# A fused AdaLN block with gated attention and routed experts: the order of work on every engine, one Newton step and the warming matmuls changed

## What was changed

It reorders work on all engines and changes some operations. On VectorE the first layer norm is issued ahead of betas and gate columns, bias is evicted by VectorE in place of ScalarE, the scaling of q and k goes ahead of the dots, and the sign and size of the gates (mod_sizes) are a step apart from mod_gates. The reciprocal root takes two steps in place of three, the second of a higher order, from another starting constant. The lower halves of q and k, and weight splits, are interleaved, and the maximum (largest) is split from the rest of the choice. On GpSimd the scatters are cut into smaller groups, some of them behind the powers of the next batch. TensorE waits for expert weights and table later, and starts each operand by its own transpose. The warming matmuls of the start are 2, 4, 14, 4 and 4 in place of 4, 16, 8 and 4. In the last batch's routing, turn, logit and rank stand a slot later, and the choice is a slot behind the maximum.

```diff
@@ -32,7 +32,7 @@
 NORM_EPS = 1e-12
-RSQRT_MAGIC = 0x5F3759DF
+RSQRT_MAGIC = 0x5F823B26
...
@@ -56,7 +56,7 @@
     STEPS = QUADS * TT
-    HEAT_START = (4, 16, 8, 4)
+    HEAT_START = (2, 4, 14, 4, 4)
     QKV_STEPS = ((2, 3, 4, 5), (0, 1, 3, 4), (0, 1, 3, 4))
...
@@ -66,9 +66,9 @@
     TURN_W_STEPS = (0, 15, 13, 8)
-    HEAT_STEPS = ((8, 9, 12, 13, 15), (6, 8, 12, 13), (6, 8, 12, 14), (2, 3, 6, 8, 10, 11, 12, 13, 14, 15))
-    LAST_CENTER, LAST_NORM, LAST_TURN, LAST_LOGIT, LAST_RANK = 0, 1, 2, 3, 5
-    MODS_FIRST = 4
+    HEAT_STEPS = ((8, 9, 12, 13, 15), (6, 8, 12, 13), (6, 8, 10, 12, 14), (2, 3, 6, 8, 10, 11, 12, 13, 14, 15))
+    LAST_CENTER, LAST_NORM, LAST_TURN, LAST_LOGIT, LAST_RANK = 0, 1, 3, 4, 6
+    MODS_FIRST = 3
     SPAIRS = 3
...
@@ -329,7 +331,7 @@
         def by_scalar(key):
-            return key[0] in ("q", "gate", "mod", "bias", "weight") or key in (("h", 0), *(("qkv", 0, tt) for tt in range(TT)))
+            return key[0] in ("q", "gate", "mod", "weight") or key in (("h", 0), *(("qkv", 0, tt) for tt in range(TT)))
...
@@ -409,12 +411,12 @@
             sp.dma_start(xin[:, 0], xs[:, 0]).then_inc(s_x[0], 16)
-            sp.dma_start(wqk[:, 0:D], w_q).then_inc(s_wqkv, 16)
-            sp.dma_start(wqk[:, D:2 * D], w_k).then_inc(s_wqkv, 16)
-            sp.dma_start(wv[:], w_v).then_inc(s_wqkv, 16)
+            sp.dma_start(wqk[:, 0:D], w_q).then_inc(s_wqk, 16)
+            sp.dma_start(wqk[:, D:2 * D], w_k).then_inc(s_wqk, 16)
             with nc.allow_non_contiguous_dma(reason="small column loads"):
...
                 sp.dma_start(bet[:], beta.rearrange("(d a) -> d a", a=1)).then_inc(s_affine, 16)
+            sp.dma_start(wv[:], w_v).then_inc(s_wv, 16)
             for b in range(1, B):
...
@@ -618,21 +620,22 @@
-            def store_rows(b, picks):
+            def store_rows(b, r0, r1):
                 pool.wait_ge(w_ready, b + 1)
                 pool.wait_ge(addr_ready, b + 1)
-                for k in picks:
-                    for tt in range(TT):
-                        n = TT * b + tt
-                        pool.indirect_dma_start(xrows, bass.IndirectOffsetOnAxis(ap=addr[:, k, n:n + 1], axis=0),
-                                                h2x[:, b % 2, k, tt], None).then_inc(x_stored[b], 16)
+                for r in range(r0, r1):
+                    k, tt = r // TT, r % TT
+                    n = TT * b + tt
+                    pool.indirect_dma_start(xrows, bass.IndirectOffsetOnAxis(ap=addr[:, k, n:n + 1], axis=0),
+                                            h2x[:, b % 2, k, tt], None).then_inc(x_stored[b], 16)
...
-            pool.wait_ge(s_wqkv, 48)
+            norm(0, 0)
+            pool.wait_ge(s_wqk, 32)
             gate_products()
-            norm(0, 0)
+            pool.wait_ge(s_wv, 16)
             value_columns()
...
@@ -642,20 +645,20 @@
             squares(1, 0)
+            pool.wait_ge(mod_ready, 1)
+            pool.wait_ge(s_bo, 16)
+            g.tensor_tensor(gab[:], mod[:, :, 2], bo[:].unsqueeze(1).to_broadcast([P, B, D]),
+                            ALU.mult).then_inc(gab_ready, 1)
             squares(1, 1)
...
             unit_qk(1)
-            pool.wait_ge(mod_ready, 1)
-            pool.wait_ge(s_bo, 16)
-            g.tensor_tensor(gab[:], mod[:, :, 2], bo[:].unsqueeze(1).to_broadcast([P, B, D]),
-                            ALU.mult).then_inc(gab_ready, 1)
             gated(1)
+            weights(2)
+            pool.wait_ge(gab_ready, 1)
+            residual(0)
             norm(2, 0)
             norm(2, 1)
-            pool.wait_ge(gab_ready, 1)
-            residual(0)
-            weights(2)
             weights(3)
...
@@ -665,33 +668,36 @@
             weights(5)
-            gated(2)
-            norm(3, 0)
-            norm(3, 1)
             residual(1)
             weights(6)
+            norm(3, 0)
+            gated(2)
+            norm(3, 1)
             weights(7)
-            store_rows(0, (0,))
+            store_rows(0, 0, 2)
             squares(3, 0)
...
             second_rows(1)
+            store_rows(0, 2, 4)
             unit_qk(3)
             weights(9)
+            residual(2)
+            weights(10)
+            store_rows(0, 4, 5)
             gated(3)
-            store_rows(0, (1,))
-            residual(2)
-            store_rows(1, range(TOP))
-            weights(10)
+            store_rows(0, 5, 8)
             weights(11)
+            store_rows(1, 0, 4)
...
             weights(12)
+            store_rows(1, 4, 8)
             weights(13)
-            store_rows(2, range(TOP))
+            store_rows(2, 0, 8)
             weights(14)
...
@@ -765,26 +771,23 @@
-            copy_mods(0, 2)
+            copy_mods(0, MODS_FIRST)
             act.wait_ge(s_affine, 32)
...
             a.activation(wscaled, wproj[:, 0:QKG], ACT.Copy, scale=gam[:, 0:1]).then_inc(wscaled_ready, 1)
-            r = full("bias")
-            a.activation(bias[:], r[:, 0:QKG], ACT.Copy).then_inc(ring_free_act, 1)
+            r = full("h", 0)
+            a.activation(hT.rearrange("p t d -> p (t d)"), r[:], ACT.Copy).then_inc(ring_free_act, 1)
             r = full("weight")
             a.activation(wproj[:, 0:QKG], r[:, 0:QKG], ACT.Copy).then_inc(ring_free_act, 1)
-            copy_mods(2, MODS_FIRST)
-            r = full("h", 0)
-            a.activation(hT.rearrange("p t d -> p (t d)"), r[:], ACT.Copy).then_inc(ring_free_act, 1)
             for tt in range(TT):
...
             copy_mods(MODS_FIRST, 2 * B)
-            gates(0)
             turned_qk(0, 0)
             turned_qk(0, 1)
+            gates(0)
             operand(0, 0)
...
@@ -954,14 +959,16 @@
                                 ALU.mult, ALU.add)
-                link(v.tensor_scalar(ss[:], ss[:], -0.5, None, ALU.mult))
-                for it in range(3):
-                    link(v.tensor_tensor(yt[:], yr[:], yr[:], ALU.mult))
-                    link(v.tensor_tensor(yt[:], yt[:], ss[:], ALU.mult))
-                    last = v.scalar_tensor_tensor(yr[:], yt[:], 1.5, yr[:], ALU.add, ALU.mult)
-                    if it < 2:
-                        link(last)
+                link(v.tensor_scalar(ss[:], ss[:], -2.0 / 9.0, None, ALU.mult))
+                link(v.tensor_tensor(yt[:], yr[:], yr[:], ALU.mult))
+                link(v.tensor_tensor(yt[:], yt[:], ss[:], ALU.mult))
+                link(v.scalar_tensor_tensor(yr[:], yt[:], 1.5, yr[:], ALU.add, ALU.mult))
+                link(v.tensor_tensor(yt[:], yr[:], yr[:], ALU.mult))
+                link(v.tensor_tensor(yt[:], yt[:], ss[:], ALU.mult))
+                link(v.scalar_tensor_tensor(yt[:], yt[:], 5.0 / 3.0, yt[:], ALU.add, ALU.mult))
+                last = v.scalar_tensor_tensor(yr[:], yt[:], 1.25, yr[:], ALU.add, ALU.mult)
                 last.then_inc(rn_ready, 1)
...
@@ -973,13 +980,11 @@
-            def prep_lo(b):
-                for a, name in enumerate(("qT", "kT")):
-                    dve.wait_ge(hi_ready, 2 * b + a + 1)
-                    r = full(name, b)
-                    v.tensor_tensor(qkT_lo[:, a], r[:], qkT_hi[:, a].bitcast(F32), ALU.subtract
-                                    ).then_inc(ring_free, 1)
+            def prep_lo(b, a):
+                dve.wait_ge(hi_ready, 2 * b + a + 1)
+                r = full(("qT", "kT")[a], b)
+                v.tensor_tensor(qkT_lo[:, a], r[:], qkT_hi[:, a].bitcast(F32), ALU.subtract).then_inc(ring_free, 1)
...
@@ -1012,7 +1017,8 @@
                 r = full("k", b, i)
-                v.tensor_copy(KA[:, i], r[:]).then_inc(ring_free, 1)
+                v.tensor_copy(KA[:, i, 0:P], r[:, 0:P]).then_inc(first_keys_ready, 1)
+                v.tensor_copy(KA[:, i, P:TT * P], r[:, P:TT * P]).then_inc(ring_free, 1)
...
@@ -1173,26 +1183,30 @@
             norms_stats(0)
+            norms_center(0)
+            norms_h(0)
             dve.wait_ge(s_affine, 32)
...
             gate_columns()
-            norms_center(0)
-            norms_h(0)
             norms_h_stats(0)
+            r = full("bias")
+            v.tensor_copy(bias[:], r[:, 0:QKG]).then_inc(ring_free, 1)
             dve.wait_ge(s_x[1], 16)
             raw_stats(xin[:, 1], st)
+            dve.wait_ge(*freed("bias"))
             for tt in range(TT):
...
             prep_rn(0)
-            prep_dots(0)
             rn = yr[:].rearrange("p (t g) -> p t g", t=TT)
...
                     [P, TT, HEADS, HD]), ALU.mult).then_inc(qn_ready, 1)
+            prep_dots(0)
             moments(st, mv, ve, var_ready)
+            prep_lo(0, 0)
+            prep_lo(0, 1)
             prep_gates(0)
-            prep_lo(0)
             prep_operands(0, 0)
...
@@ -1203,8 +1217,11 @@
             dve.wait_ge(consts_ready, 1)
+            sign, size = fT[:].rearrange("p (b d) -> p b d", d=D), h2T[:]
             prep_qkv(1, 0)
+            mod_sizes(0, sign, size)
             prep_qkv(1, 1)
+            mod_gates(0, sign, size)
             prep_qkv(1, 2)
...
```

(61 more changed lines are left out.)

## The program it belongs to

```python
# x (4, 512, 128); 16 heads of 8; 8 experts, F = 344, the best 2 of 8 for each token
h = layernorm(x) * (1 + ca) + sa                     # ca, sa, ... from silu(c) @ wmod
n = layernorm(h) * gamma + beta
q, k = l2_normalize(n @ w_q), l2_normalize(n @ w_k)  # by head
v = h @ w_v
res = 0.5 + 0.5 * tanh((q @ k.T - 0.27) * 15)
res = res * gate_q(q)[..., :, None] * gate_k(k)[..., None, :]
x = x + ga * ((res @ v) @ w_o + b_o)
h = layernorm(x) * (1 + cb) + sb
w, idx = top_k(h @ Ws + bs, 2); w = softmax(w)
x = x + gb * sum_over_chosen_e(w * (silu(h @ Wg[e]) * (h @ Wu[e])) @ Wd[e])
```

## Where the time went without the edit

| | |
|---|---|
| median of 3 runs (range) | 291.47 us (290.98 to 295.14) |
| profiled execution, time / span | 291.03 us / 289.3 us |
| busy share PE, DVE, ACT, POOL | 84%, 64%, 63%, 48% |
| tanh on ScalarE (L800) | 128 times, 1043 ns, from 29.3 to 176.4 us |
| idle of ScalarE before tanh, waiting for scores | 17.5 us |
| granted clock, mean | 0.955 |

### Its profile

How to read it: one execution, slowest core, us unless ns; L and a number is a source line. 1 busy time by engine, 2 the same in 40 slices (tenths; PEclk the granted TensorE clock), 3 DMA queues, 4 the chain that set the end, 5 groups by cost and what they waited for, 6 DMA issues and landing times.

```text
span 289.3 us, 6015 instructions
## 1 busy us (share of the span) xinstructions
PE 241.9 (84%) x1654; PEld 140.0 (48%) x1665; DVE 186.3 (64%) x643; ACT 181.8 (63%) x305; POOL 137.7 (48%) x183
## 2 busy tenths in 40 slices
PE   2897998799999879999995995798999999999500
PEld 1453332233334213333331321798899999999400
DVE  6687849787896697966542771677845454545146
ACT  2552889698898957887986994334545454545100
POOL 6304544516343267346875176133777444444500
PEclk9999999799999999997999999799999999999855
DMA  4330346033443345003534211221324322110183
GB/s 121 126 99 19 93 103 168 3 92 101 124 124 86 95 105 146 24 24 94 148 94 105 67 49 40 64 69 55 103 79 117 97 69 68 48 36 29 45 313 122
DMA packets 25687, 25.79 MB, mean 89 GB/s; under 512 B 6152, under 2 KB 18504, under 8 KB 25656
## 3 DMA queue, kind: packets, MB, share of 16 engines
q1 hardware_dynamic: 21704, 19.62, 25.0%
q0 software_dynamic: 2272, 4.72, 5.1%
q10 hardware_dynamic: 1680, 1.07, 1.2%
HBM read 10.75 MB, written 6.78 MB: 61 GB/s over the span
## 4 chain that ended last, share of the span: by engine, by line
PE 40%; DVE 26%; issue 12%; POOL 11%; DMA 6%; ACT 2%; SPq 1%; DVEq 0%; POOLq 0%; ACTq 0%
PE S L1569 8%; POOL xrows L627 6%; PE AV L1556 3%; PE AV L1426 3%; PE S L1537 3%; PE R L1368 3%; PE R L1556 3%; PE S L1538 2%; PE S L1539 2%; PE S L1540 2%; PE S L1542 2%; DMA bet<-in_L_attn_beta 2%; PE S L1541 2%; DVE h2x L1050 2%; PE R L1358 2%
## 5 line engine op out<-in xcount | busy, mean ns | idle before, releaser
L800 ACT ACTIVATE tanh<-S 128x1024 f32<-128x1024 f32 x128 | 121.5, 1043 | 17.6 <-PE S L1413 17.5
L1426 PE MATMUL AV<-tanh,gvz 128*32 128x512 f32 x512 | 71.4, 619 | 4.5 <-POOL wul L552 1.8
L704 POOL DMA_INDIRECT yrows<-proj,qkT x39 | 37.3, 957 | 34.9 <-DVE proj L1332 31.1
L826 ACT ACTIVATE sg<-S 128x344 f32<-128x344 f32 x39 | 17.8, 457 | 43.0 <-PE S L1542 43.0
L1413 PEld LDWEIGHTS S<-QA,KA 32*128 32x128 f32 x256 | 13.9, 184 | 57.9 <-ACT tanh L800 35.2
L1323 DVE SCALAR_TENSOR_TENSOR hid<-sg,qkT,S 128x344 f32<-128x344 f32 x39 | 22.3, 572 | 29.9 <-ACT sg L826 29.5
L627 POOL DMA_INDIRECT xrows<-h2x,addr x32 | 31.5, 984 | 14.0 <-issue 8.8
L1413 PE MATMUL S<-QA,KA 32*128 32x512 f32 x256 | 35.8, 501 | 1.8 <-ACT tanh L800 0.9
L1569 PE MATMUL S<-wd,hidT 128*128 (+1 forms) x234 | 32.6, 275 | 0.0
L1569 PEld LDWEIGHTS S<-wd,hidT 128*128 128x128 f32 (+1 forms) x234 | 29.2, 191 | 0.2 <-issue 0.2
L1426 PEld LDWEIGHTS AV<-tanh,gvz 128*32 128x32 f32 x512 | 11.0, 109 | 19.8 <-issue 9.9
(11 more groups left out here) (232 smaller groups left out, 455.9 us busy)
## 6 DMA issues: line engine op xcount, KB each, us to landing
QA<-qkT SPq DMA_DIRECT2D x60, 64.0 KB, 2.1
KA<-qkT SPq DMA_DIRECT2D x60, 64.0 KB, 2.1
qkT<-xrows SPq DMA_DIRECT2D x39, 66.0 KB, 1.8
wraw<-in_L_ffn_Wg SPq DMA_DIRECT2D x8, 172.0 KB, 3.1
wraw<-in_L_ffn_Wu SPq DMA_DIRECT2D x8, 172.0 KB, 2.3
xin<-in_L_attn_x SPq DMA_DIRECT2D x4, 256.0 KB, 6.0
wd<-in_L_ffn_Wd SPq DMA_DIRECT2D x8, 128.0 KB
room<-yrows SPq DMA_DIRECT2D x4, 256.0 KB, 4.6
```

Source lines behind the costliest of these rows:

```text
L704: pool.indirect_dma_start(yrows, bass.IndirectOffsetOnAxis(ap=xg.bitcast(I32)[:, j % XRING, D:D + 1], axis=0), yv[:, j % YRING], None).the ...
L800: a.activation(tanh[:, n % 4], S[:, n % SPAIRS], ACT.Tanh, bias=-THRESHOLD * SHARPNESS, scale=SHARPNESS).then_inc(tanh_ready, 1)
L1426: last = mm(AV[32 * lane:32 * lane + 32, :], gvz[:, kt, i, lane], tanh[:, n % 4, lane % 2], start=s == 0, stop=s == STEPS - 1)
```

## Expected

The prediction took ScalarE's 128 tanh to bound the kernel up to about 176 us and TensorE from 190 us. Its terms, 2.0 + 3.5 + 0.5 + 1.0 = 7.0 us off 291.5, gave 284.5 us, range 280.5 to 288.5.

## Measured

Change in run time: -3.9%.

The kernel after takes 281.39 us (median of 4 runs, 279.38 to 282.68) against 292.4 us before in the same comparison: a ratio of 0.9607 with a 95% interval of 0.9509 to 0.9704, 11 us less. The profiled execution of after took 282.68 us, the slowest of its four, and that of before 291.03 us, so the two traces show 8.4 us of it (spans 289.3 and 280.9 us).

A forecast was written before the change was run, and what follows sets the result against it.

The forecast's parts named there:

- the start: Ahead of the first tanh: norm not waiting for beta, shorter Newton root, dots behind scaling, fewer warming matmuls; 2.0 us saved.
- the hand-over: From the last tanh to the experts, where ScalarE idled 4.20 us: the third batch's scatters start earlier; 0.5 us saved.
- the experts: Expert stage: choosing in one slot left TensorE idle 0.72 us; choosing in two slots saves about 1 us.
- The middle: ScalarE's waits of 2.69 us (turned keys of batch 1) and 2.71 us (at 157 us): 3.5 of 5.4 us saved.
- A boundary can take some back: Reason for counting only 3.5 of ScalarE's 5.4 us of waits: a batch boundary may lose part of the gain.
- The power behind twelve scatters: GpSimd's norm power, queued behind twelve scatters: VectorE waited 5.48 us for it, so ScalarE idled 2.71 us at 157 us.
- The way to slower: Less warming work lowers the clock; score and value matmuls take up to twice as long through batch 0: about 298 us; slower 0.04.

## Afterwards

### Why the prediction came true, and where its terms were off

**The outcome.** 284.5 us were predicted, in a range of 280.5 to 288.5 and with 0.64 for faster by over 2%; 281.39 us were measured, inside the range and 11 us below before, against 7.0 us forecast. The main cause is what the prediction took as its largest term, late pieces of work that stopped ScalarE between two batches: three moves that make them earlier (the gates' arithmetic of VectorE in two earlier parts, a norm power of GpSimd ahead of the gated values, the scatters in smaller groups with four of them behind a power), put alone into the kernel before, gave 285.82 us and a ratio of 0.975 (0.9692 to 0.9808), 7.7 of the 11 us. That the sum came out near is in part luck. In the two traces the start kept 0.9 us where the sum had 2.0, the boundaries between batches less the loss behind them gave 6.9 where it had 3.5, the hand-over lost 0.5 where it had a gain of 0.5, and the experts gave 0.8 where it had 1.0. A boundary that was not counted made up for the start and the hand-over.

**The start, 2.0 us, was over-sized for what it was to be worth.** The sum took what is saved ahead of the first tanh as gain of the whole. The first tanh came 2.59 us earlier, but eight steps later, at the first batch's eighth step, only 0.87 us were left. 1.1 us of the loss is the gates' arithmetic, now in VectorE's way there: with it put back that step started at 42.86 us in place of 43.98, and it started at 43.95 us in another trace with the arithmetic early, both with the granted clock at 1.00 from 26 to 32 us. The clock takes none of it that shows: it was 0.75 and 0.68 there in the trace of after, and the step came no later (43.98 against 43.95 us). The other 0.6 us of the loss stay open.

**The middle, 3.5 us, missed a whole boundary.** The sum held two waits of ScalarE, 2.69 and 2.71 us, and took 3.5 of their 5.4 us. Those two boundaries gave 2.7 and 2.6 us by the traces. The third, from batch 1 to 2, gave 2.6 us more, and 4.0 us when the fall of the clock that only the trace of after has there is taken out (1.4 us). It stood in no term, because ScalarE's waits there are short ones in a row (0.85, 0.71, 2.18, 0.57, 0.40 and 1.16 us, 5.9 in all) and not one long one. TensorE's rows show their causes. 1.24 us ahead of the rank, behind the late power, was gone when that power alone was moved ahead. 0.71 us was gone with the scatters alone spread: a small operation of VectorE had lasted 1.71 us, until GpSimd's squares ended, and then took 0.17. The third wait, 1.73 us, was 1.46 us with the three moves and 0.39 to 0.40 us in the full change. The larger part of that step is the cast of the addresses, which lasted 1.30 us until GpSimd's sum ended (1.29 with the three moves) and took 0.17 us in the full change, where GpSimd has made that sum earlier; the smaller is one weight split in place of two on VectorE, 0.32 us in place of 0.58. Neither was run alone. "A boundary can take some back" was right too: 1.1 us was lost between the last batch's eighth step and the last tanh.

**The power behind twelve scatters** was the right mechanism. With the scatters alone spread the wait of 2.71 us fell to 0.41 and the stretch from the third batch to the fourth took 34.30 us in place of 37.89, or of 36.5 if the fall of the clock there is taken out in full. But four scatters put back in front of it cost nothing in the whole (279.46 us): a power 3.7 us late made a wait of 1.01 us, one 5.4 us late a wait of 2.71, so about 3 us of lateness are free. And the four scatters behind the power have a price of their own. GpSimd then works while VectorE chooses experts, one operation of 0.19 us took 1.62 us, the rank came late, and 1.1 us was lost.

**One move alone lost at the next wait what it won at its boundary, in its one trace.** The fourth batch's power alone took 1.8 us off its boundary in the kernel before (39.36 to about 37.5 us without the fall of the clock). The kernel took 291.66 us, a ratio of 0.9954 (0.9915 to 0.9993), which leaves between 0.2 and 2.5 us. In its trace GpSimd's queue of scatters released the next power at 152.70 us, as before at 152.87, though the loop came 1.2 us earlier, and ScalarE's wait there grew from 2.71 to 5.24 us. The times are too wide to say that the gains of single moves do not add up. In the full change, which leaves slack around it, the same power cost only 0.4 us when moved back. The earlier sum on GpSimd, the shorter root and the interleaved weight splits were not put into the kernel before alone.

**The hand-over, 0.5 us, brought nothing.** Its wait went from 4.20 to 4.46 us. The prediction took it that the scatters would gain more than the loop; the first of the third batch's eight started 7.64 us earlier (158.24 against 165.88 us), after a lead of 8.81 us at the last batch's eighth step, as the choice ahead of the scatters was slowed, and the last tanh ended 7.72 us earlier. The later wait for weights and table gained no visible time: the lead was 7.72 us at the last tanh and 7.25 us at the first silu.

**The experts, 1 us, were right in direction, and 0.4 to 0.8 us in size.** The lead grew from 7.25 to 8.08 us. With the choice back in one slot the stretch from the last tanh to the last silu took 92.10 us in place of 91.26. But from the first silu to the last, five traces of kernels with the choice in one slot took 82.31 to 83.03 us (mean 82.69) and five with it in two slots 82.11 to 82.45 us (mean 82.27). TensorE's idle 0.72 us, from which the term was taken, was gone, but an idle time of 0.76 us stands behind the second of the two slots.

**The way to slower**, a falling clock in batch 0, happened, but not its price. The level was half for some 3 us and cost nothing that the eighth step shows. In a trace of the same instructions in which it was half for 7 us, from 27 to 34 us, that step started at 44.99 us, 1.0 us later. The prediction feared 13. Nor was less warming work its cause: with eight matmuls in place of four it came too, and with four it stayed away in two other traces.

What is left between the three moves alone (0.975) and the change (0.9607) is 4.2 us. By the traces these are 1.2 us of the start, 0.2 us of the first boundary, 1.4 us of the boundary from batch 1 to 2, 0.5 us of the next (without the falls of the clock) and 0.7 us from the last tanh to the last silu. The last is mostly the hand-over, whose wait was 5.10 us with the three moves. None of these was put into the kernel before alone, so their causes are read from the traces and not shown.

### What to carry to other kernels

Where one engine sets the pace, sum its short waits by stretch as well as its long ones, and look at the rows of the engine that feeds it: three boundaries of like worth looked like two here. A late piece costs its lateness less its slack. Where a queue on another engine keeps its own time, taking one stall away can only move the loop up to the next, as one trace here shows, so remove the stalls together or the last one first. Before ordering long operations of GpSimd behind a critical one, see what short operations of VectorE they will fall on.

### What was not expected of the hardware

- A short operation of VectorE can last until an operation of GpSimd ends. The choice's addition took 1.62 us and ended at 155.15 us, when GpSimd's subtract, also with two inputs in SBUF, ended at 155.09; with GpSimd idle it took 0.19 us. The Trainium skill, page "SBUF — State Buffer", section "SBUF: two separate sides", says that VectorE and GpSimd share a pair of ports as an exclusive lock for a whole instruction. This trace agrees with it in how the two ends fall together; which of the two held the ports first it does not show, as VectorE's operation is recorded from 153.53 us and GpSimd's subtract from 154.15, behind a scatter. The price was 1.1 us of the loop. Operations with one input were drawn out as well: a cast of 128x8 took 1.30 us in place of 0.17 and ended at 104.52 us, GpSimd's sum at 104.50.
- Falls of the clock to 1.2 GHz differ between executions of the same instructions: none from 88 to 92 and 126 to 130 us in one kernel, both in another with the same instructions so far, 1.4 us each. The change took 282.68 us at a mean granted clock of 0.95 and 279.38 us at 0.971, so an edit worth under 1% shows in the stretches of its trace and hardly in its time.
- After TensorE had idled 3.02 us the clock stayed at 1.00, and eight value matmuls took 1.07 us; after 4.03 us it was 0.50 from 155 to 158 us, and they took 1.94 us. The length of the idle time does not settle it: in the kernel before it was also 0.50 from 55 to 58 us, after TensorE had idled 1.93 us. The Trainium skill, page "TensorE: Matmul & The Clock Gate", section "Part 1: The HAM clock gate (the "warmup" mystery)", calls the slow level the default that activity lifts. By that rule, the falls of the clock in busy stretches, as at 88 us with TensorE busy for all 4 us, would not be there; the traces show them and not what causes them.
